# Second attention layer of a two-layer gated cross-attention block: gathers first on GpSimd, token transposes between the first maxima, heads normalised in the same turn

### What does this kernel compute?

```python
x = x + tanh(g_xattn[0]) * L0_xattn(layernorm(x), ctx)   # 16 heads of 16, 77 context rows
x = x + tanh(g_ffn[0])   * L0_moe(layernorm(x))          # 16 experts, top 2, and a shared one
x = x + tanh(g_xattn[1]) * L1_xattn(layernorm(x), ctx)   # the layer that the change touches
x = x + tanh(g_ffn[1])   * L1_ffn(layernorm(x))          # quantised, with a depthwise convolution

def L1_xattn(Q, K, V, Wq, Wk, Wv, Wo):       # x is 32 x 256 x 256, ctx 32 x 77 x 256, all float32
    q, k, v = split(Q @ Wq.T), split(K @ Wk.T), split(V @ Wv.T)
    attn = softmax(einsum('bhsd,bhtd->bhst', q, k) / sqrt(16))
    return merge(einsum('bhst,bhtd->bhsd', attn, v)) @ Wo.T
```

### What was edited?

In the second layer only: on GpSimd `gather(i + 4)` becomes the first step of the turn. On TensorE `tokens_T(i + 2)` moves from behind `scores_T(i, 1)` to between `maxima` 0 and 1. On VectorE `output_low(i - 1)` moves ahead of `largest` 0, `queries_low(i + 1)` moves from the head of the turn to between `largest` 0 and 1, and the heads of sequence i are normalised near the end of turn i, ahead of `norm(i + 3)`, where before they were normalised at the head of turn i + 1. The first layer's order stays; no operation is added or removed.

```diff
 # TensorE, second layer
                         if there(i + 1):
                             maxima(i + 1, 1 - par, 0)
+                        if there(i + 2):
+                            tokens_T(i + 2)
+                        if there(i + 1):
                             maxima(i + 1, 1 - par, 1)
                         if there(i):
                             scores_T(i, par, 1)
-                        if there(i + 2):
-                            tokens_T(i + 2)
 # VectorE
-                    if there(i - 1):
-                        normalise(i - 1)
-                    if there(i + 1):
-                        queries_low(i + 1, 1 - par)
                     if router:
+                        if there(i - 1):
+                            normalise(i - 1)
+                        if there(i + 1):
+                            queries_low(i + 1, 1 - par)
...
                     else:
-                        if there(i + 1):
-                            largest(i + 1, 0)
                         if there(i - 1):
                             output_low(i - 1)
                         if there(i + 1):
+                            largest(i + 1, 0)
+                            queries_low(i + 1, 1 - par)
                             largest(i + 1, 1)
...
                         if there(i + 2):
                             tokens_low(i + 2)
-                    if par == 0 and there(i + 2):
-                        keys_low(i + 2)
+                        if par == 0 and there(i + 2):
+                            keys_low(i + 2)
+                        if there(i):
+                            normalise(i)
                     if there(i + 3):
                         norm(i + 3)
 # GpSimd
                 def body(i, r):
                     par = r % 2
+                    if combine and there(i + 4):
+                        gather(i + 4, par)
                     if there(i + 3):
                         rsqrt(i + 3)
...
-                    if combine and there(i + 4):
-                        gather(i + 4, par)
```

### Where does the old version spend its time?

The page is one execution under the profiler, slowest core; times in us unless marked ns, Lnnn a source line. Parts: engine busy times, 40 slices in busy tenths (PEclk is TensorE's granted clock), DMA queues, the critical chain, the costliest instruction groups (busy, mean ns, idle before and its releaser), DMA issues.

```text
span 2024.9 us, 46979 instructions
## 1 busy us (share of the span) xinstructions
PE 1666.6 (82%) x15607; PEld 1379.7 (68%) x15608; DVE 1355.9 (67%) x3435; ACT 1067.3 (53%) x1888; POOL 902.2 (45%) x1136
## 2 busy tenths in 40 slices
PE   5999999996488869999488888888885777777776
PEld 4777777775488858888356666666664677676765
DVE  4677777774956535555467666676645888888886
ACT  2566665664132223333144444444445888888886
POOL 2344333431377780000344444444415666666663
PEclk7999999997699989999779999999996888888888
DMA  5222122220043335555211111111100000000000
GB/s 158 65 66 74 57 74 64 63 65 1 31 151 130 127 112 156 157 158 157 84 39 36 38 40 38 42 34 37 42 4 1 22 16 21 16 16 21 16 21 21
DMA packets 123136, 124.85 MB, mean 62 GB/s; under 512 B 12096, under 2 KB 112448, under 8 KB 123072
## 3 DMA queue, kind: packets, MB, share of 16 engines
q1 hardware_dynamic: 110784, 90.42, 14.8%
q0 software_dynamic: 12288, 33.57, 5.2%
HBM read 61.03 MB, written 62.91 MB: 61 GB/s over the span
## 4 chain that ended last, share of the span: by engine, by line
PE 45%; POOL 20%; issue 16%; DVE 8%; ACT 7%; DMA 3%; POOLq 1%; SPq 0%; DVEq 0%; ACTq 0%
PE psum L1467 7%; POOL slot_x L1203 6%; PE psum L515 5%; PE psum L524 5%; PE psum L560 4%; POOL cv L1819 4%; PE psum L451 4%; ACT prob L714 3%; PE psum L464 3%; PE psum L1482 3%; PE psum L537 3%; POOL yg L1023 2%; DMA yg<-slot_y,idx 2%; PE psum L482 2%; PE psum L1448 2%
## 5 line engine op out<-in xcount | busy, mean ns | idle before, releaser
L714 ACT ACTIVATE prob<-psum 77x2048 f32<-77x2048 f32 x128 | 240.0, 1875 | 132.0 <-PE psum L515 131.1
L863 DVE TENSOR_REDUCE mx<-psum 128x8 f32<-128x616 f32 x256 | 204.2, 798 | 116.2 <-PE psum L482 115.6
L1819 POOL TENSOR_TENSOR cv<-cv,left 128x512 f32<-128x512 f32 x128 | 163.1, 1274 | 150.6 <-DVE cv L1642 150.6
L976 POOL TENSOR_TENSOR rstd<-var,half_neg 128x2 f32<-128x2 f32 x64 | 45.5, 712 | 333.0 <-DVE var L809 333.0
L993 POOL TENSOR_TENSOR kBh<-kTh,cst 128x308 fp32r<-128x308 f32 x128 | 87.8, 705 | 155.7 <-ACT kTh L681 63.9
L482 PE MATMUL psum<-kBh,qh 64*128 64x308 f32 x512 | 108.4, 419 | 59.2 <-DVE mx L863 55.4
L1736 ACT ACTIVATE cv<-psum,cb,cw 128x256 f32<-128x256 f32 x256 | 155.3, 607 | 0.0
L1467 PE MATMUL psum<-w_gu,xeT 128*128 x576 | 153.0, 389 | 0.0
L1203 POOL DMA_INDIRECT slot_x<-xb,sidx x128 | 129.9, 1015 | 45.5 <-issue 45.2
L1023 POOL DMA_INDIRECT yg<-slot_y,idx x128 | 124.8, 975 | 34.8 <-issue 34.8
L482 PEld LDWEIGHTS psum<-kBh,qh 64*128 64x128 f32 x512 | 49.5, 190 | 127.3 <-DVE mx L863 70.7
(11 more groups left out here) (236 smaller groups left out, 4971.2 us busy)
## 6 DMA issues: line engine op xcount, KB each, us to landing
slot_x<-zeros SPq DMA_DIRECT2D x32, 576.0 KB, 4.5
xe<-slot_x SPq DMA_DIRECT2D x144, 128.0 KB, 2.0
slot_y<-ye SPq DMA_DIRECT2D x144, 128.0 KB, 1.7
x<-in_x SPq DMA_DIRECT2D x32, 256.0 KB, 3.0
out<-x SPq DMA_DIRECT2D x32, 256.0 KB, 2.1
ctx<-in_ctxT SPq DMA_DIRECT2D x32, 154.0 KB, 3.0
slot_x<-xb,sidx POOLq DMA_INDIRECT x128, 2.4
w_dn<-in_We_down SPq DMA_DIRECT2D x2, 1024.0 KB, 6.2
```

Of the source, the lines that this page charges most:

```text
L714: act.activation(prob[0:CTX, HH * hf:HH * (hf + 1), :].rearrange("p h n -> p (h n)"), row_banks[0:CTX, :], ACT.Exp, scale=DK ** -0.5).then ...
L863: dve.tensor_reduce(mx[:, t, :].rearrange("p (g s r) -> p g s r", g=2, s=2)[:, :, :, 2 * hf:2 * hf + 2], pair.rearrange("p (g c) -> p g c" ...
L1819: pool.tensor_tensor(c, c, left[:, 2 * b:2 * b + 2, :], ALU.add).then_inc(S("conv"), 1)
```

### How fast was the old version?

| | before |
|---|---|
| median of 3 runs | 2020.43 us (2017.74 to 2025.32) |
| the profiled execution | 2026.71 us, span 2024.9 us |
| TensorE busy | 1666.6 us (82%) |
| VectorE busy | 1355.9 us (67%) |
| ScalarE busy | 1067.3 us (53%) |
| GpSimd busy | 902.2 us (45%) |
| granted clock, mean | 0.906 |

### What was expected?

The prediction took TensorE to bound the second attention layer, with all gain from its waits: 17 + 19 + 7 = 43 us, with turns outside the window and clock about 50 us, giving 1970 us, between 1943 and 2000 us 8 times in 10.

### What happened to the run time?

Faster: a run takes 3.6% less time than it did.

| | before | after |
|---|---|---|
| median | 2022.88 us (2017.74 to 2027.52, 4 runs) | 1950.27 us (1943.69 to 1954.74, 4 runs) |
| ratio | | 0.9639, 95% interval 0.9598 to 0.968 |
| the profiled execution | 2026.71 us, span 2024.9 us | 1953.57 us, span 1951.7 us |
| TensorE busy | 1666.6 us (82%) | 1650.2 us (85%) |
| GpSimd busy | 902.2 us (45%) | 903.7 us (46%) |

The kernel is 72.6 us faster. The layer's first weighing of gathered rows begins at 988.4 us in the trace of before and at 988.8 us after, and its last residual 75.9 us earlier: all of the gain arises inside the second attention layer. A turn is counted from one reciprocal of `normalise` to the next. The changed file has up to five lines more above a given place, so L863 is now L864, L875 is L876 and L1023 is L1028.

A forecast was written before the change was run, and what follows sets the result against it.

The forecast's parts named there:

- its rule: Second attention layer: the whole difference comes out of TensorE's short recurring waits, whose savings add up.
- TensorE sets the pace: Second attention layer: the tensor engine bounds the time, busy 385.75 of 450 us, some 16 us a turn.
- the 17 us of TensorE's longer waits: TensorE's waits for later maxima, held up by statistics behind late gathers; gathers first on GpSimd removes these 17 us.
- The terms as additive: Second attention layer: savings of 17, 19 and 7 us sum to 43 us, before window and clock additions.
- 19 us for the token transposes: TensorE between first and second scores: transposes now lie inside that stretch, saving 32 x 0.6 = 19 us.
- 7 us for the heads: Heads normalised before the token norm: the 6.9 us that the transposes of the heads waited go.
- The clock as "some us": TensorE in the second attention layer: some us come back from the clock when the engine rests less.
- The way to slower: VectorE's chain of maxima lengthens about 0.7 us a turn, more than is gained: 2040 us; slower by over 0.5%: 0.05.

The follow-up runs named there:

- the new order alone: The changed kernel with the gathers put back to the end of GpSimd's turn: 2025.88 us, ratio 1.0008.

### Why was the prediction right, and where its steps were off?

**The main cause.** Before, every two turns were paced by a loop through GpSimd: keys projected, spread on GpSimd, the gathers queued behind the spread, their landing, the statistics of the next turn, and on to the next keys. A pair of turns took 31.4 us so, and 26.3 us after. Putting the gathers first on GpSimd broke the loop, since each then stands ahead of the spread of its turn. That alone gave 38 of the 73 us (ratio 0.981 against 0.9639 for the whole change), and without it the rest of the change gave nothing (ratio 1.0008). Moving the gathers ahead of the spread only, not ahead of the inverse roots, gave the same 0.9805, and lengthening the loop by 30 us of GpSimd work made the kernel 46 us slower.

**Direction and time.** The forecast, 1970 us with a range of 1943 to 2000 us, held the measured 1950.27 us near its lower end; the gain was under-called, 50 us against 73. That late gathers cost time, and that an earlier place on GpSimd mends it, was reasoned rightly. That the sum came so near is partly luck, as its rule was wrong: by it the new order alone would have saved some 26 us, and it saved nothing.

**"TensorE sets the pace."** That was the step that failed. TensorE was busy 85% of the middle of the layer and each of its rests was short, but the pair of turns was set by a loop of which TensorE is only a part: of some 32 us, about 15 pass from the keys through ScalarE, GpSimd, the gathers and VectorE to the value projection. TensorE's busy share hid that. Reading the waits by their sizes alone, the prediction took the 17 us of TensorE's longer waits as the price of the late gathers. They cost 38 us. With the gathers first alone a turn fell from 15.7 to 14.3 us; TensorE's rests account for 0.8 us of that, and the other 0.6 us is less busy time for the same matmuls, whose clock rose from 0.95 to 0.98.

**The terms as additive.** The prediction added 19 us for the token transposes and 7 us for the heads to the gathers' 17. Undone one at a time in the changed kernel they are worth 16 and 12 us, each with an interval of some 10 us either way; the pair of turns in the traces, 27.3 and 27.0 us against 26.3, says the same. So the transposes were sized well and the heads, it seems, too low: with them put back TensorE's wait for maxima rose as well, from 2.9 to 5.2 us in 350. But with the gathers late both together were worth nothing. VectorE reached the statistics earlier and waited longer for rows, 39.1 us in 350 against 33.0 before, and TensorE's wait for the last maxima rose to some 2.7 us, once in two turns, where some 1.4 us had been usual. The one part that did lie on the loop, the token transposes of even turns, some 0.6 us a pair, left a pair only 0.3 us shorter, and the value projection behind the longer wait ran at the lower clock every time, where before it did so half the time. Of the 35 us that the order gave behind early gathers, 28 are these two; the other 7 us are within the noise of these figures, and no run tells whether they belong to the two moved low parts on VectorE.

**The clock as "some us".** This term was sized too low. The granted clock in the middle of the layer rose from 0.95 to 1.00. A loss of 0.05 of a turn of 15.7 us is 0.8 us, or some 25 us over 32 turns, a third of the gain; the same matmuls kept TensorE busy 13.4 us a turn before and 12.5 us after, which says the same. Both are estimates from the traces, as no run changes the clock alone. With the gathers first alone it was 0.98, and with either half of the new order added 1.00. So it comes back with the waits, in part already with the gathers, and is contained in the 38 us of the gathers and the 35 us of the order, not added to them.

**The way to slower.** It was feared that the low part of the queries between two reductions, and the normalisation waiting for the last transposes, would lengthen VectorE's chain. VectorE does wait for those transposes, 17.6 us in 350, but it did before as well, 20.4 us. TensorE meanwhile works on the value projection and the transposes themselves, and its wait for maxima fell from 35.1 to 2.9 us.

### What carries over to other kernels?

In a software pipeline across engines, look for a loop that returns to itself after one or more turns, not only for the busiest engine: follow the chain of waits over two full turns and see whether it passes through an engine that is busy half the time. While such a loop holds, what is saved outside it turns into a longer wait at it, so a part that shows nothing when tried alone may be worth a lot after the loop is cut. An early request (here a gather whose indices are long known) belongs ahead of a step in the same queue that waits for something late in the turn, here the keys. Not every wait of another engine matters: the gathers lost nothing measurable behind the inverse roots, which wait for VectorE (0.9805 against 0.981).

### What did the hardware show?

TensorE fell to its lower clock after rests that look harmless, but not after each of them. Two odd turns of the kernel before:

```profile
1209.19 0.41 PE L482 MATMUL psum<-kBh,qh 64*128 64x308 f32 x2 [1.45 <-DVE mx L863]
1209.97 1.95 PE L451 MATMUL psum<-w_att,ctx 128*77 128x256 f32 x8 [0.38 <-DVE x L887]
...
1239.09 0.62 PE L482 MATMUL psum<-kBh,qh 64*128 64x308 f32 x2 [1.35 <-DVE mx L863]
1239.87 3.17 PE L451 MATMUL psum<-w_att,ctx 128*77 128x256 f32 x8 [0.16 <-DVE x L887]
```

In the second the granted clock was 0.74 in the two microseconds that held the end of the wait and 0.50 in the next two. Of nine such waits of 1.35 to 1.46 us between 1050 and 1400 us, five were followed by value matmuls that took 2.86 to 3.45 us, and four by the same eight in 1.95 us. With the new order and late gathers all twelve waits, 2.04 to 3.09 us, were followed by the slow form, 3.01 to 3.70 us. In the changed kernel, where the clock stays at its upper level in the middle of the layer, the eight always take 1.95 us there. Rests of 0.9 us once a turn left the clock at 1.00 when the token transposes were put back.

The Trainium skill, page "TensorE: Matmul & The Clock Gate", section "A second HAM failure mode: psum-queue depth-cycling", says that frequent short rests between groups of matmuls can make the clock swing between its two levels and cost throughput between the bursts; the traces agree, with a mean of 0.95 before and 1.00 after.

GpSimd kept the gathers in the order of its program although the slots that give their indices are written before the layer: the four issues of an even turn began 3.4 us after ScalarE began to copy the keys (1257.75 to 1261.17 us), behind a spread that they don't need. The same page of the Trainium skill, section "Architectural detail: the array is 16× 32×32, not 1× 128×128", says that GpSimd takes instructions strictly first in, first out in each of its cores; the trace agrees in so far as no gather went ahead of the spread.
